# Plain-step weights read earlier, their multiplications interleaved, and the second pair's routing moved forward

## The diff under test

The plain part of the first table is read right behind that table's other parts, ahead of the second table. On GpSimd, `weigh` and `add` move from between scales 12 to 15 to between scales 7 to 11, and the final sum into `acc` comes before scale 13. The second pair's token statistics, token transposes, logits, search and dispatch transpose stand earlier on their engines. Three plain projections share bank 6 and the fourth has bank 7. `untranspose` and `finish_first` move from behind step 15 to behind steps 12 and 13.

```diff
--- before.py
+++ after.py
@@ -234,7 +234,7 @@
         dispatch_psum = bank[7][0:E * J, 0:P]
 
         def plain_psum(n):
-            return bank[6 + n // 2]
+            return bank[6 + n // 3]
 
         acc_psum = [bank[6], bank[7]]
         ps_r = bank[6]
@@ -277,10 +277,9 @@
                         sp.dma_start(disp[halves[two], q, own, :], dispatch_v[two, q, own, :].partition_broadcast(HALF)).then_inc(disp_in[q][i][two], 16)
 
             write_table(0)
-            read_table(0, (0, 1, 2))
+            read_table(0, (0, 1, 2, 3))
             write_table(1)
             read_table(1, (0, 1, 2, 3))
-            read_table(0, (3,))
             sp.wait_ge(o_made, 1)
             sp.dma_start(out_v[:, 0, :], o_buf[:, 0, :]).then_inc(o_out[0], 16)
             sp.wait_ge(o_left, 1)
@@ -362,23 +361,26 @@
             token_inverse(1, 0)
             scale(4)
             weights(1)
-            for n in range(5, 12):
+            for n in range(5, EP):
                 scale(n)
             weigh(0)
-            scale(12)
             weigh(1)
             add(1)
-            scale(13)
+            scale(8)
+            scale(9)
             weigh(2)
             add(2)
-            scale(14)
+            scale(10)
             weigh(3)
             add(3)
-            scale(15)
+            scale(11)
+            scale(12)
 
             pool.wait_ge(acc_kept, 1)
             pool.wait_ge(summed, PLAIN - 1)
             nc.gpsimd.tensor_tensor(acc[:, 0, :], acc[:, 0, :], y_buf[:, 0, :], ALU.add).then_inc(summed, 1)
+            for n in range(13, STEPS):
+                scale(n)
 
         @block.scalar
         def _(act):
@@ -454,15 +456,15 @@
             silu(0)
             keep_dispatch(0)
             silu(1)
+            keep_tokens()
             keep_plain(0)
             silu(2)
-            keep_tokens()
-            silu(3)
             keep_plain(1)
             share(1)
+            silu(3)
+            keep_dispatch(1)
             keep_plain(2)
             silu(4)
-            keep_dispatch(1)
             silu(5)
             keep_plain(3)
             for n in range(6, STEPS):
@@ -664,25 +666,23 @@
                 stage_of(stage, c)
             search(0)
             find(0)
-            hidden(0, 0)
-            hidden(0, 1)
             token_statistics(1, 0)
             token_aggregate(1, 0)
             token_spreads(1, 0)
-            hidden(1, 0)
-            hidden(1, 1)
+            hidden(0, 0)
+            hidden(0, 1)
             token_normalise(1, 0)
-            hidden(2, 0)
-            hidden(2, 1)
-            hidden(3, 0)
-            hidden(3, 1)
+            for n in range(1, 3):
+                for e in range(2):
+                    hidden(n, e)
             search(1)
             find(1)
-            for n in range(4, STEPS):
+            for n in range(3, STEPS):
                 for e in range(2):
                     hidden(n, e)
-            finish_first(0)
-            finish_first(1)
+                if n == 13:
+                    finish_first(0)
+                    finish_first(1)
             dve.wait_ge(last_right, 1)
             nc.vector.tensor_copy(o_buf[:, 1, J * C // 2:], ps_last[1][:, 0:J * C // 2]).then_inc(o_right, 1)
 
@@ -832,11 +832,12 @@
             def project_plain(n):
                 pe.wait_ge(hidden_made, 2 * n + 2)
 
-                if n in (1, 3):
+                if n == 0:
+                    pe.wait_ge(logits_kept, 1)
+                elif n < PLAIN - 1:
                     pe.wait_ge(y_kept, n)
                 else:
-                    pe.wait_ge(logits_kept, n // 2 + 1)
-                if n == 3:
+                    pe.wait_ge(logits_kept, 2)
                     pe.wait_ge(dT_kept, PAIRS)
                 for e in range(2):
                     last = nc.tensor.matmul(plain_psum(n)[halves[e], :], w3[:, 2 * n + e, :], g_buf[:, n % G_BUFS, e, :], start=True, stop=True)
@@ -846,7 +847,7 @@
                 q, k = divmod(n, EP)
                 pe.wait_ge(hidden_made, 2 * n + 2)
                 if n == PLAIN:
-                    pe.wait_ge(y_kept, 2)
+                    pe.wait_ge(y_kept, PLAIN - 1)
                 if n == EP:
                     pe.wait_ge(y_kept, PLAIN)
                     pe.wait_ge(dT_kept, PAIRS)
@@ -893,27 +894,27 @@
             expand(0)
             transpose_dispatch(0)
             expand(1)
+            pe.wait_ge(dT_kept, 1)
+            turn_tokens(1, slice(0, J))
             pe.wait_ge(w3_in, 16)
             project_plain(0)
             expand(2)
-            pe.wait_ge(dT_kept, 1)
-            turn_tokens(1, slice(0, J))
+            logits(1)
+            project_plain(1)
             expand(3)
-            project_plain(1)
-            logits(1)
+            transpose_dispatch(1)
             project_plain(2)
-            for n in range(4, STEPS, 2):
+            expand(4)
+            expand(5)
+            project_plain(3)
+            project(4)
+            for n in range(6, STEPS, 2):
                 expand(n)
-                if n == 4:
-                    pe.wait_ge(y_kept, 3)
-                    transpose_dispatch(1)
                 expand(n + 1)
-                if n == 4:
-                    project_plain(3)
-                else:
-                    project(n - 1)
+                project(n - 1)
                 project(n)
-            untranspose()
+                if n == 12:
+                    untranspose()
             for i in range(2):
                 residual_last(i)
             project_last(0)
```

## The program it belongs to

```python
def _ln_c(v, eps=1e-06): ...      # layer norm over the 64 channels
x = x + conv_ref(_ln_c(x))        # covariance pooling, 5 Newton steps, two convs, gate
t = x as (32, 256 tokens, 64)
# mixture of experts on u = _ln_t(t): D = 64, 16 experts, hidden 128
logits = einsum('bsd,de->bse', u, gate_w) + gate_b
top_probs, top_idx = top_k(softmax(logits), 2)
dispatch = sum(one_hot(top_idx) * (top_probs / sum(top_probs)))
hidden = silu(einsum('bsd,edh->bseh', u, w1)) * einsum('bsd,edh->bseh', u, w2)
expert_out = einsum('bseh,eho->bseo', hidden, w3)
t = t + einsum('bseo,bse->bso', expert_out, dispatch)
```

## The kernel as it stood

| what | value |
|---|---|
| time, median of 3 runs | 92.94 us |
| profiled execution: its time; span of the slowest core | 94.01 us; 92.2 us |
| spans of the eight cores | 89.0 to 92.2 us |
| TensorE busy, share of the span | 75.8 us, 82% |
| GpSimd busy, share of the span | 34.2 us, 37% |
| mean TensorE clock granted on the slowest core | 0.975 |
| table part of 512 KB, issue to landing (median of 4) | 12.3 us |
| transposing `acc` back (L861) in the chain that ended last | 0.59 us |

### Profiler output for the unedited kernel

The page is one execution under the profiler, slowest core; times in us unless marked ns, Lnnn a source line. Parts: engine busy times, 40 slices in busy tenths (PEclk is TensorE's granted clock), DMA queues, the critical chain, the costliest instruction groups (busy, mean ns, idle before and its releaser), DMA issues.

```text
span 92.2 us, 1332 instructions; the slowest of 8 cores (89.0 to 92.2 us)
## 1 busy us (share of the span) xinstructions
PE 75.8 (82%) x400; PEld 37.2 (40%) x400; DVE 45.0 (49%) x175; ACT 32.5 (35%) x81; POOL 34.2 (37%) x59
## 2 busy tenths in 40 slices
PE   0029999884979999998999999999932989959990
PEld 0014667773573232443342524334302432423690
DVE  4678643439827587557452471725500235144401
ACT  6005524330403345752624542727220042342210
POOL 5335002022301240500891460280039999991000
PEclk9999999999999999999999999999997599999997
DMA  1515978200000003840004697899500000000011
GB/s 46 73 26 110 211 150 181 54 7 0 0 0 0 0 14 114 237 108 7 0 14 103 140 88 196 247 230 229 135 4 0 0 7 0 0 0 0 0 57 57
DMA packets 8295, 6.56 MB, mean 71 GB/s; under 512 B 3424, under 2 KB 6240, under 8 KB 8288
## 3 DMA queue, kind: packets, MB, share of 16 engines
q1 hardware_dynamic: 8288, 6.47, 32.3%
HBM read 6.14 MB, written 0.33 MB: 70 GB/s over the span
## 4 chain that ended last, share of the span: by engine, by line
PE 41%; DMA 15%; POOL 13%; issue 12%; DVE 8%; SPq 6%; ACT 1%; DVEq 0%; POOLq 0%
DMA disp<-dispatch 9%; PE bank L821 8%; PE bank L693 6%; SPq L277 6%; POOL y_buf L351 5%; PE bank L826 5%; DMA xs<-in_x 4%; POOL y_buf L357 4%; PE bank L842 3%; POOL xd L346 3%; PE bank L855 2%; DMA dispatch<-dT 2%; PE bank L874 2%; PE bank L720 2%; PE bank L708 2%
## 5 line engine op out<-in xcount | busy, mean ns | idle before, releaser
L652 DVE TENSOR_TENSOR g_buf<-s_buf,bank 128x512 f32<-128x512 f32 x32 | 22.0, 688 | 28.8 <-ACT s_buf L447 19.2
L821 PE MATMUL bank<-xst,w_in 64*128 64x512 f32 x64 | 33.4, 668 | 0.0
L447 ACT ACTIVATE s_buf<-bank 128x512 f32<-128x512 f32 x32 | 19.0, 597 | 29.5 <-PE bank L821 29.5
L829 PE MATMUL bank<-xd,w_in 64*128 64x512 f32 x48 | 20.8, 653 | 4.5 <-POOL xd L346 4.5
L346 POOL TENSOR_TENSOR xd<-xst,disp 128x512 f32<-128x512 f32 x12 | 15.1, 1271 | 10.8 <-PE bank L829 8.1
L821 PEld LDWEIGHTS bank<-xst,w_in 64*128 64x128 f32 x64 | 12.1, 210 | 11.7 <-issue 10.4
L829 PEld LDWEIGHTS bank<-xd,w_in 64*128 64x128 f32 x48 | 7.4, 196 | 10.4 <-issue 6.3
L855 PE MATMUL bank<-g_buf,w 128*64 128x512 f32 x44 | 10.7, 604 | 0.0
L826 PE MATMUL bank<-xst,w_in 64*128 64x512 f32 x16 | 10.5, 787 | 0.0
L351 POOL TENSOR_TENSOR y_buf<-y_buf,disp 128x512 f32<-128x512 f32 x4 | 5.1, 1265 | 6.4 <-issue 6.4
L708 PE MATMUL bank<-ident,xn 128*128 128x128 f32 x4 | 1.8, 463 | 6.3 <-DVE xn L553 6.3
(11 more groups left out here) (122 smaller groups left out, 87.6 us busy)
## 6 DMA issues: line engine op xcount, KB each, us to landing
disp<-dispatch SPq DMA_DIRECT2D x4, 512.0 KB, 12.3
w_in<-in_L_ffn_w SPq DMA_DIRECT2D x4, 256.0 KB, 6.2
disp<-dispatch SPq DMA_DIRECT2D x8, 128.0 KB, 3.4
disp<-dispatch SPq DMA_DIRECT2D x4, 256.0 KB, 6.2
w<-in_L_ffn_w SPq DMA_DIRECT2D x1, 512.0 KB, 6.2
xs<-in_x SPq DMA_DIRECT2D x2, 128.0 KB, 3.0
out<-o_buf SPq DMA_DIRECT2D x1, 128.0 KB, 1.7
out<-o_buf SPq DMA_DIRECT2D x2, 64.0 KB, 1.6
```

The source lines that it names most:

```text
L447: nc.scalar.activation(s_buf[:, done % S_BUFS, :], ps_h1[done % TRIPLE][:, :], ACT.Silu).then_inc(silu_done, 1)
L652: nc.vector.tensor_tensor(g_buf[:, n % G_BUFS, e, :], s_buf[:, done % S_BUFS, :], ps_h2[done % TRIPLE][:, :], ALU.mult).then_inc(hidden_ma ...
L821: nc.tensor.matmul(ps_h1[done % TRIPLE][:, :], w_in[halves[1 - e], k, e, :], xst[halves[1 - e], q, :], start=True, stop=True).then_inc(h1_ ...
L829: nc.tensor.matmul(ps_h2[done % TRIPLE][:, :], w_in[own, k, e, :], xd[own, (scaled(n) - 1) % XD_BUFS, :], start=True, stop=True).then_inc( ...
```

## On the chip

The edit saved 7.1% of the run time.

The kernel after takes 86.26 us (median of 4 runs, 85.82 to 87.12) against 93.09 us before (median of 4, 91.99 to 93.54): ratio 0.929, 95% interval 0.917 to 0.941, 6.8 us less. The profiled execution took 85.82 us; its cores span 81.8 to 84.0 us, where those of before spanned 89.0 to 92.2. The medians of the eight spans, 82.8 and 90.25 us, differ by 7.45 us.

The account below looks back on a forecast made before the run. GpSimd was taken to bound the kernel after 66 us, and TensorE to the end after the change. Last projections 7.9 us earlier, tail 0.6 more, against 0.9 for waits: 7.6 us less, 85.3 us, range 83.6 to 87.8.

Parts of the forecast that it names:

- The wait for the plain part goes: GpSimd's first weighing: its 6.42 us wait, until 68.31, is removed, as the plain part lands near 46 us.
- A weighing and an addition with every scale cost TensorE time: GpSimd after the first weighing: three operations of 1.26 us stand between two scales, and TensorE waits for each.
- TensorE-bound from there to the end: Steps to the end: GpSimd through at about 69 to 70 us, TensorE's last projections at 76.3 instead of 84.21.
- 0.9 us lost at the front to closer routing: Second pair's logits, search and transpose follow each other more closely, and the waits there cost 0.9 us.
- The second table's write is slowed by the plain part: Write queues behind the plain part; at 115 GB/s 9 us, scales 10 to 12 two to four microseconds late: 88 us.
- The transposing back leaves the tail: Kernel's end: transposing back moves ahead of the last pair, about 0.6 us there, and the tail is 0.6 us shorter.
- The size: Whole kernel: 7.6 us less, 85.3 us.
- The feared falling clock: Both tables move at the lower rate on all cores, TensorE waits for the second pair's scales, its clock falls: 94 us.

## Review

### Why the prediction was right, and where it missed

The main cause of the measured outcome: the plain steps' part of the first table, 1 MB, was the last of 3 MB of table reads, and GpSimd's first weighing, with scale 12 behind it in program order, waited 6.4 us for it (68.31 us on the slowest core). With nothing changed but the place of that read the kernel takes 87.13 us, where the kernel before, timed together with it, took 93.14: 6.0 us less, ratio 0.936. The whole change brings 93.09 to 86.26, 6.8 us less (ratio 0.929, 0.917 to 0.941). With only the second pair's routing moved forward, so that all later reads start 3.3 us earlier (median of the cores), it takes 89.15 us, from 93.14.

- **The wait for the plain part goes.** Right for the long wait, 6.42 us before. The part was said to land near 46 us, at 227 GB/s; the engines moved 248 GB/s, and the first weighing starts at 46.64. A wait of 1.94 us is left, because scale 7 ended at 44.70 and not at 48.64, where the prediction had left it: GpSimd's share of the routing, and the scales behind it, came about 4 us earlier (40.97 instead of 44.92).
- **A weighing and an addition with every scale cost TensorE time.** Right in kind, but small. (Two operations stand between two scales, not three; with the scale itself they are the three.) With the read moved and this order kept, scale 15 came late, which made TensorE's steps 14 and 15 0.6 to 2.1 us longer than a dense pair, where steps 12 and 13 lost 0.3 at most; moving the weighings as well is worth 0.8 us by the medians (87.13 and 86.30), and the intervals of the two ratios overlap.
- **TensorE-bound from there to the end.** This step failed. GpSimd was through at 68.95 us, near the forecast (69 to 70), but that is in part luck: it was done with scale 7 3.9 us earlier than reckoned and then spent as long in the two waits of 1.94 and 2.01 us for table transfers. And a total that fits says nothing of each scale's turn. Scale 11 stands behind two pairs of weighing and addition, and TensorE's steps 10 and 11 take 1.0 to 2.1 us too long on seven of eight cores. With scale 11 put ahead of the fourth weighing the kernel takes 84.19 us, and that stretch is dense on seven of eight cores. The waits for the second table probably have a share in the hole, but no run separates it: the hole was longest (2.1 and 1.8 us) on the two cores where scale 9 had waited 2.01 and 1.53 us for that table.
- **0.9 us lost at the front to closer routing.** Wrong in sign: TensorE reached the projections after step 7 at 51.5 us instead of 52.4 (medians of the eight cores), 0.9 us earlier. No row stood behind that term. On the slowest core the same point came 2.3 us earlier (51.45 instead of 53.72), and 2.4 us were lost again in the next two stretches, 2.1 of them in the hole at scale 11, which is why the last projections came at 76.43, close to the 76.3 us that the forecast had before it took off the 0.9. That agreement is luck.
- **The second table's write is slowed by the plain part.** Right that it is: it went out 3.1 us earlier (medians of the cores) and its reads no earlier, though it had taken 1.8 us before. The reason given, its place in the queue, is not supported as the main one: issued by ScalarE on a queue of its own the write still took 3.3 to 6.3 us (median 4.2), against 3.7 to 5.7 us (median 5.0) on SyncE's queue. The Trainium skill, "DMA: Bandwidth & Descriptors", section "Issuing engines are not separate DMA queues", says that DMAs from different engines run on the same 16 DMA engines and interleave; with a DMA share of 0.79 to 0.97 of the core's engines between 39 and 45 us in that run, the trace agrees. By the section "Queues, rings and completion order" of the same page of the Trainium skill, a semaphore increment lands only after every earlier write of that DMA engine, across its queues; the landing of the write together with the plain part fits that, and no run here separates it from plain sharing.
- **The transposing back leaves the tail.** No gain of its own, since TensorE does the same work earlier and is the bound. On the slowest core 0.6 us were added ahead of the last projections (6.09 us behind those of the pair before, where a dense pair takes 5.50) and 0.4 taken behind them (7.6 us from their start to the end of the span, where it was 8.0); the forecast had put 0.6 there.
- **The size.** The forecast was 85.3 us, 7.6 less; 86.26 came, 6.8 less. The sum was built on the slowest core of an execution of 94.01 us, 1.1 above the median of 92.94 from which it was then subtracted. That core had also waited longest: its last projections started at 84.21, where the median core's started at 82.3. By the medians of the cores these projections came 7.1 us earlier (82.3 to 75.2), which with the 0.4 us of the tail is the 7.45 us between the medians of the spans. The main mechanism was right, and this term was mis-sized by taking the worst core's wait as everybody's.

The feared falling clock played no part. Before, TensorE's granted clock was 0.81 and 0.76 in these two windows on the slowest core (the number ahead of the last two), so it was below its full level of 2.4 GHz for a part of each; in the first TensorE was busy 1.07 of 4 us.

```profile
68.00:72.00 4.00, 1.07 (x3) 0.71 (x5) 0.00 (x0) 0.34 (x1) 3.69 (x3) 0.81 0.00 0
72.00:76.00 4.00, 3.71 (x13) 1.62 (x10) 1.48 (x3) 1.08 (x2) 3.84 (x5) 0.76 0.02 4
```

GpSimd, busy 3.69 and 3.84 of 4 us, set the pace there: TensorE waited for its scales at 70.93 us (3.22 us) and at 74.72 us (0.29 us). After, the wait of 1.03 us left the clock at 1.00 in 60 to 66 us.

### What to carry to other kernels

When an engine takes its work in program order, the piece of data that lands last may hold up work that does not need it: order the transfers by the turn of their first user (moving one read brought 6.0 of the 6.8 us here), and compare each user's turn with its consumer's, not only the totals. Two edits that shorten the same wait do not add up (6.0 and 4.0 us alone, 6.8 together with the rest), so try each alone before crediting a bundle. Before a small write is sent behind a large read, look at how busy the DMA engines are, since another queue may not shield it.

### What the runs showed of the hardware

A 32 KB write to DRAM had its readers released after 1.8 us with nearly idle DMA engines (in the kernel before, and with only the second pair's routing moved) and after 3.7 to 5.7 us on the eight cores of the kernel after, while 1 MB of broadcast reads was under way; issued by ScalarE on a queue of its own it was 3.3 to 6.3 us. I had expected the other queue to restore the 1.8 us.
